# One split per slot: moving GpSimd's splits, a residual product and the sends among the slots of an attention pipeline

**Profiler page.** One profiled execution on the slowest core, in us unless ns is written; L12 is line 12 of the kernel. 1 busy time (PEld: TensorE's weight loads), 2 busy tenths in 40 slices (PEclk: granted clock), 3 DMA queues, 4 the chain that ended last, 5 costly groups with the idle time before them and its releaser, 6 DMA issues.

```text
span 978.2 us, 15544 instructions
## 1 busy us (share of the span) xinstructions
PE 708.8 (72%) x4732; PEld 468.4 (48%) x4732; DVE 548.1 (56%) x1990; ACT 376.5 (38%) x827; POOL 653.4 (67%) x624
## 2 busy tenths in 40 slices
PE   4779998997997988978978761101999898887200
PEld 3335555564563554554545431100888677676100
DVE  3476678779879778788788853600222222222038
ACT  2145654554554554545534521000344333433100
POOL 5206341588887887888885857775488888887630
PEclk9789998997997997999989985555899999999655
DMA  8594995275557536625446398002899999888878
GB/s 309 164 356 153 341 331 197 83 236 194 185 179 242 179 126 220 195 100 171 158 131 206 109 267 243 10 7 77 206 279 271 269 216 168 163 156 187 206 224 322
DMA packets 165134, 191.60 MB, mean 196 GB/s; under 512 B 21497, under 2 KB 146581, under 8 KB 165052
## 3 DMA queue, kind: packets, MB, share of 16 engines
q1 hardware_dynamic: 128636, 134.27, 43.0%
q0 software_dynamic: 30720, 38.03, 19.1%
q10 hardware_dynamic: 5696, 18.30, 5.0%
HBM read 100.77 MB, written 110.67 MB: 216 GB/s over the span
## 4 chain that ended last, share of the span: by engine, by line
PE 30%; DVE 24%; DMA 14%; POOL 13%; issue 10%; ACT 4%; SPq 3%; ACTq 1%; POOLq 0%; DVEq 0%
DMA acc_d<-ys,xg 9%; POOL acc_d L729 7%; DVE junk L1254 6%; POOL slots_d L645 5%; PE stageA L957 5%; PE scoresT L1186 3%; PE scores L985 3%; PE outT L1027 3%; PE scoresT L1007 3%; PE stageA L967 2%; PE scoresT L1011 2%; DVE pairs L1319 2%; SPq L355 2%; PE stageC L1082 2%; DMA xt<-L_attn_x_dram 1%
## 5 line engine op out<-in xcount | busy, mean ns | idle before, releaser
L645 POOL DMA_INDIRECT slots_d<-H,dest x256 | 258.6, 1010 | 79.9 <-issue 58.7
L729 POOL DMA_INDIRECT acc_d<-ys,xg x128 | 198.0, 1547 | 63.4 <-ACT ys L891 30.4
L1254 DVE CUSTOM_DVE_ANT_0 junk<-scores,mask 128x256 bf16<-128x256 f32 x512 | 187.1, 420 | 51.6 <-PE scores L985 51.2
L783 ACT ACTIVATE PT<-scoresT 128x512 f32<-128x512 f32 (+1 forms) x320 | 154.5, 508 | 134.8 <-PE scoresT L1011 132.0
L1186 PE MATMUL scoresT<-xgT,wgu 128*128 128x256 f32 x512 | 128.9, 396 | 23.5 <-ACT xgT L878 23.2
L985 PE MATMUL scores<-Ks,Qs 96*128 96x256 bf16 x512 | 105.9, 292 | 43.3 <-DVE mrowmax L1254 40.8
L1007 PE MATMUL scoresT<-mask,identb 128*128 128x512 bf16 (+1 forms) x320 | 114.6, 358 | 9.3 <-DMA Qs<-MT 6.0
L1186 PEld LDWEIGHTS scoresT<-xgT,wgu 128*128 128x128 f32 x512 | 97.2, 196 | 48.2 <-ACT xgT L878 34.5
L1011 PE MATMUL scoresT<-Qs,Ks 98*128 98x256 bf16 (+1 forms) x640 | 115.1, 263 | 0.0
L1027 PE MATMUL outT<-PT,Va 128*32 128x256 f32 (+1 forms) x1280 | 91.8, 360 | 0.0
L598 POOL TENSOR_TENSOR r<-p,parts 128x512 f32<-128x512 f32 x32 | 39.2, 1225 | 75.7 <-ACT parts L775 74.1
(11 more groups left out here) (195 smaller groups left out, 1219.6 us busy)
## 6 DMA issues: line engine op xcount, KB each, us to landing
xg<-slots_d SPq DMA_DIRECT2D x64, 324.0 KB, 4.1
slots_d<-blank ACTq DMA_DIRECT2D x26, 648.0 KB, 5.3
parts_d<-parts SPq DMA_DIRECT2D x32, 384.0 KB, 2.6
Qs<-parts_d SPq DMA_DIRECT2D x96, 128.0 KB
Ks<-parts_d SPq DMA_DIRECT2D x90, 128.0 KB
acc_d<-zero SPq DMA_DIRECT2D x32, 272.0 KB
wgu<-L_ffn_w_gate_dram SPq DMA_DIRECT2D x64, 128.0 KB, 3.5
wgu<-L_ffn_w_up_dram SPq DMA_DIRECT2D x64, 128.0 KB, 3.5
```

What stands on the lines that cost most here:

```text
L645: pool.indirect_dma_start(out=slots_d[:, :], in_=H2[bt.par][:, t, :], in_offset=None, out_offset=bass.IndirectOffsetOnAxis(ap=dest[bt.par] ...
L729: pool.indirect_dma_start(out=acc_d[ACC[e]][:, :], in_=ys[e % NY][:, h, :], in_offset=None, out_offset=bass.IndirectOffsetOnAxis(ap=xg[e % ...
L783: sc_.activation(PT[m % NPT][:, :, 0:w], src, ACT.Exp).then_inc(sems["exp"], 1)
L1254: ins = v.tensor_tensor_reduce(out=junk[:, i, :], in0=bS[n % 2][:, i * 2 * P:(i + 1) * 2 * P], in1=mask[:, edge, :], scale=1.0, scalar=TAK ...
```

**Timings so far.**

| | before |
|---|---|
| median of 3 runs | 979.88 us (978.62 to 982.16) |
| profiled execution: time, span | 979.95 us, 978.2 us |
| PE, DVE, ACT busy | 708.8, 548.1, 376.5 us |
| POOL busy | 653.4 us, of it 258.6 us the 256 sends |
| GpSimd's two stretches of wide work beside them | 198.0 us adding experts' rows, 39.2 us in the 32 first steps of a split |
| chain that ended last | PE 30%, DVE 24%, DMA 14%, POOL 13%, issue 10% |

**Computes.**

```python
B, S, D = 8, 512, 256            # 4096 tokens
h = layernorm(x) * (1 + ca) + sa
q, k, v = heads(h @ w_qkv + b_qkv)                    # 16 heads of 16
attn = softmax(q @ k.T * 16 ** -0.5 + band_mask)      # |i - j| <= 64
x = x + ga * (attn @ v @ w_out + b_out)
h = layernorm(x) * (1 + cb) + sb
scores = sigmoid(h @ gate_w.T)                        # 64 experts, 8 groups
e, w = top8_of_best_4_groups(scores + gate_bias), 2.5 * scores / sum
buf[e, pos] = h[token]                                # pos < 256
y = (silu(buf @ w_gate) * (buf @ w_up)) @ w_down
x = x + gb * segment_sum(w * y[e, pos])
```

**Modification.** Steps of batch b by slot. The third step of the first half's splits ends in slot 4 instead of slot 2, that of the second half's in slot 13 instead of slot 10. The stores of the parts and the loads of the stacks follow them. The product of the residual, `xs`, goes from slot 11 to slot 15 and its store from 10 to 16. The sends are dealt anew over the slots (slot 20 is the first slot of the second batch behind); their sum stays 32. Batch 1 goes by a table of its own for its projection, which is not changed.

```diff
-    split=(-1, 0, 0, 1, 1, 2, 8, 8, 9, 9, 10, 10), store=(1, 3, 10, 11), stack=(4, 12), v=(9, 11, 13),
+    split=(-1, 0, 1, 2, 3, 4, 8, 9, 10, 11, 12, 13), store=(2, 5, 11, 14), stack=(6, 15), v=(9, 11, 13),
...
-    xb=(2,), onT=(2, 3), op=(4, 5), x1=(4, 5), x1_store=(10,), xs=(11,), stats2=(4, 5), c_rstd=(5, 6), ...
+    xb=(2,), onT=(2, 3), op=(4, 5), x1=(4, 5), x1_store=(16,), xs=(15,), stats2=(4, 5), c_rstd=(5, 6), ...
...
-SEND = {20: 1, 21: 1, 22: 1, 23: 1, 24: 1, 25: 2, 26: 3, 27: 2, 28: 2, 29: 1, 30: 2, 31: 2, 32: 2, 33: 1, 34: 1,
-        35: 2, 36: 2, 37: 1, 38: 2, 39: 2}
+SEND = {21: 1, 23: 1, 24: 1, 25: 2, 26: 1, 27: 3, 28: 2, 29: 2, 30: 1, 31: 2, 32: 1, 33: 2, 34: 2, 35: 1, 36: 3,
+        37: 2, 38: 3, 39: 2}
```

More of the change, by code:

```diff
@@ L75 @@
     load_x=(-14,), stats=(-11, -10), a_rstd=(-9,), a_norm=(-6,), a_mod=(-9,), hT=(-4, -3), proj=(-2, -1, 7, 8),
-    split=(-1, 0, 0, 1, 1, 2, 8, 8, 9, 9, 10, 10), store=(1, 3, 10, 11), stack=(4, 12), v=(9, 11, 13),
-    xb=(2,), onT=(2, 3), op=(4, 5), x1=(4, 5), x1_store=(10,), xs=(11,), stats2=(4, 5), c_rstd=(5, 6), xhat=(6, 7), norm2=(7, 8),
+    split=(-1, 0, 1, 2, 3, 4, 8, 9, 10, 11, 12, 13), store=(2, 5, 11, 14), stack=(6, 15), v=(9, 11, 13),
+    xb=(2,), onT=(2, 3), op=(4, 5), x1=(4, 5), x1_store=(16,), xs=(15,), stats2=(4, 5), c_rstd=(5, 6), xhat=(6, 7), norm2=(7, 8),
     h2T=(9, 10), lg=(11,), route=(12, 13, 13, 14, 14, 15, 15, 16, 16, 17, 18, 18), cnt=(18,), key=(19,), zero=(3,),
```

**Predicted.** The prediction took TensorE as busy most of the attention stage, VectorE as the limit in the routing slots and GpSimd as close to full. Its sum was 979.9 + 11 - 3 - 4 = 984 us, between 967 and 995 us.

**Outcome.** Run time went up by 0.83%.

| | before | after |
|---|---|---|
| median | 979.25 us (976.64 to 983.80, 10 runs) | 988.01 us (985.42 to 991.18, 10 runs) |
| profiled execution: time, span | 979.95, 978.2 us | 988.21, 986.5 us |
| ratio | | 1.0083, 95% interval 1.0059 to 1.0108 |
| TensorE clock granted, mean | 0.87 | 0.86 |

The change makes the kernel 8.8 us slower. The page after: busy time and share of the span of each engine, then the chain of waits by engine.

The account below looks back on a forecast made before the run.

Parts of the forecast that it names:

- GpSimd's work stays the same and better packing can give at most its 15.6 us of waits for ScalarE: Attention stage: only order and slot move, so GpSimd's work per batch stays; packing gains at most 15.6 us over 340 us.
- A VectorE operation that meets a running GpSimd product ends with it; three new ones beside routing cost 1.8 us a batch, 11 us in all: Slots 11 to 13: each split costs VectorE about 0.8 us, less 0.6 us saved ahead of routing; 11 us over six batches.
- The residual's product still lies in routing, so its move costs nothing: Routing slots: the residual's product lies among routing steps before and after, four slots later; no term in the sum.
- The broken pair gives back 3 us: Pair at 460.61: breaking it returns up to 1.2 of 1.9 us; counted 0.5 us a batch, 3 us, as the bias add follows.
- The earlier load of x gives back 4 us: Load of x goes ahead of the stack's load, removing most of VectorE's 6.7 us of waits; counted 4 us.
- Together the pair and the load give back 7 us: The two gains in the sum: 3 us from the broken pair and 4 us from the earlier load of x.

**Why the kernel became slower, and where the prediction held.**

The kernel went from 979.25 to 988.01 us, and the main cause is the second half of the splits. With one step per slot, two of the fourth split's three GpSimd operations (1.18 us each, in slots 11 to 13 from the second batch on) run beside routing steps of VectorE (the small operations that choose the experts), and each holds one until it has ended itself. Over the stretch from 216 to 600 us the sum with the bias went from a mean of 819 to 1211 ns and the first pairs from 292 to 814 ns. This reaches the end: the attention stage's last outputs were taken at 589.0 us instead of 574.6. Two runs show the cause. With the second half's splits back in slots 8 to 10, two per slot, and all else as changed, the kernel took 975.8 us, 12.2 less. With the fourth split's operations left in their slots and shrunk to 8 of 512 columns, and stores, loads and order untouched, it took 973.8 us, 14.2 less, and the first pairs fell to 311 ns; the same shrinking of the second split, in slots 2 to 4, gave 989.9 us and no gain. So it is neither the later transfers nor the amount of GpSimd's work, but the place of it.

Point by point:

- *GpSimd's work stays the same and better packing can give at most its 15.6 us of waits for ScalarE.* Its work stayed, and packing gave nothing: those waits rose to 30.1 us. They were 30.1 us too with the fourth split shrunk, at 973.8 us, so they didn't make the kernel slow.
- *A VectorE operation that meets a running GpSimd product ends with it; three new ones beside routing cost 1.8 us a batch, 11 us in all.* This held, and so did the size: undoing them gave 12.2 us, and shrinking the fourth split 14.2. The terms inside differ a little. In the batch at 434 us the first of the three operations held almost nothing, and the other two held 1.2 and 1.6 us. The Trainium skill ("SBUF — State Buffer", section "Who interferes with whom") says that a VectorE instruction with two SBUF inputs contends with a GpSimd instruction that reads SBUF, and one with at most one SBUF input outside certain fast modes does not. The trace agrees on both: the first pairs, two SBUF inputs, took 2.19 us for two instead of 0.62; the row maximum at 434.64, with scores from PSUM and only the mask from SBUF, took its usual 0.42 us with a wide GpSimd operation running. The scaling of the maxima and the destinations, with one input tensor each, were held too (the destinations from a mean of 266 to 932 ns); whether they ran in such a fast mode no run shows.
- *The residual's product still lies in routing, so its move costs nothing.* This held. With it back in slot 11, the kernel took 987.7 us. On VectorE, too, it costs about the same at either place: in slot 15 it meets the comparisons, which gained 10.9 us, and before it met mostly the later pairs and the sums of the groups, which took 8.9 and 1.4 us longer then.
- *The broken pair gives back 3 us.* The pair is two steps of a first-half split that ran right behind each other and held one small VectorE step for both their lengths. The two steps that scale the maxima went from 20.1 to 16.7 us busy over 216 to 600 us, 3.4 us. Whether the time followed is not shown: with the second split shrunk, the second of these steps fell from 7.6 to 3.9 us and the kernel took 989.9 us, no less.
- *The earlier load of x gives back 4 us.* VectorE's 6.7 us of waits for x went to nothing, as predicted. Two of these loads, 5.3 and 5.0 us from issue to landing at 275 and 344 us, lay on the chain that ended last in the kernel before, and in the changed kernel none behind the first 61 us did.
- *Together the pair and the load give back 7 us.* This is the step that fell short. With the second half's splits put back, all the rest of the change together (first half, residual's product, sends, load of x) was worth 3.1 us (978.9 to 975.8 us). No run separates the pair from the load, so which of the two was priced too high is open.
- *Not in the sum: the loss in the stage is larger than the loss at the end.* The attention stage ended 14.4 us late and the program 8.3 us in the profiled executions. Of that, 3.8 us come back as GpSimd's sends fill an idle wait for a load (6.68 us before, 1.51 after). The last 2.9 us come back in the expert stage, for which no run shows a cause.

The predicted 984 us lies 4 us low: 7 us were counted as given back and 3.1 came, and the splits cost 12.2 us instead of 11.

What stays open is the interplay of the parts. Moving the second half's splits alone, from the kernel before, cost 18 us, so in that company the rest of the change is worth 9 us and not 3; VectorE's waits for x were 9.3 us there and none in the changed kernel, but that these account for the difference was not tried. The whole change with the sends dealt as before took 993.1 us against 988.0, with overlapping intervals. The traces of these two show GpSimd's wide operations meeting other steps (the groups' sums at a mean of 630 and 1228 ns against 214). How many holds a given deal of the sends causes was not something that any simple count here foretold. Nor does one row of waits rank the kernels: TensorE's waits for VectorE's maxima rose from 34.2 to 45.5 us with the change, but were 31.9 us with the second half's splits moved alone, which took 997.2 us.

**What to carry to other kernels.**

Before GpSimd's wide operations are spread evenly over the slots, look in which slots VectorE sets the pace, and keep them out of those: here three operations of 1.18 us per batch cost 12 us in all there, over six batches, and with two of them per slot ahead of routing the kernel took 975.8 us against 988.0. Judge a move of such work by VectorE's mean durations of the same operation, before and after, and in every batch, since the residual's product held a step for 1.4 us in one batch and for 3.0 in others. GpSimd's total busy time says nothing (653.4 and 649.2 us). And don't count VectorE's gains as time unless they lie where it sets the pace: one of the steps that scale the maxima took 3.7 us less when the second split was shrunk, and the kernel was no faster.

**What the hardware showed that was not expected.**

- A VectorE operation can be held by a GpSimd operation that the trace shows as starting after it. The second comparison starts at 446.00 (445.55 plus 0.45 for the first), would be over at 446.4, and lasts to 449.18, with the product from 446.52 to 448.88; `sfc` starts at 437.84, 0.14 us ahead of the split at 437.98, and is held all the same. In both cases a send stood on GpSimd just ahead. Whether the wide operation claims its access before its recorded start was not tried.
- With two wide GpSimd operations in a row, a waiting VectorE operation sometimes got in between and sometimes not. In the kernel before, the scaling from 460.75 to 462.93 lasted across the boundary of two splits at 461.72. In the kernel after, the scaling from 473.43 ended at 474.27, at the boundary of the sum that ended at 474.24 and the split that started at 474.20. What decides it no run shows.
- A held operation ended 0.03 to 0.30 us behind the end of the GpSimd operation's record: 474.27 against 474.24 for a small scaling, 441.67 against 441.52 for a pair, 439.45 against 439.16 for the sum with the bias.
